# A graph-network kernel: the counting front of its edge sort is rebuilt, the weights and first indices of both convolutions are loaded one stage earlier, and long operations of the send stage are split

**Profile.** How to read it: one execution, slowest core, us unless ns; L and a number is a source line. 1 busy time by engine, 2 the same in 40 slices (tenths; PEclk the granted TensorE clock), 3 DMA queues, 4 the chain that set the end, 5 groups by cost and what they waited for, 6 DMA issues and landing times. The chain is left out here.

```text
span 3183.7 us, 44274 instructions
## 1 busy us (share of the span) xinstructions
PE 1870.7 (59%) x12429; PEld 1390.2 (44%) x12429; DVE 1768.8 (56%) x5444; ACT 570.7 (18%) x1494; POOL 2063.5 (65%) x2016
## 2 busy tenths in 40 slices
PE   4410000135444444427999999999985566666666
PEld 3310000034444444424555556666654455555555
DVE  6997666613333333335767666656547556666664
ACT  3200000010000000002232232233211222222221
POOL 4277777767777777768766666556300777777774
PEclk9999999999999999999999999999965778777887
DMA  4333322000000000012211212111200111111111
GB/s 181 92 113 94 92 80 77 4 4 15 15 14 15 15 15 15 13 40 64 55 44 44 53 32 54 42 42 43 46 1 7 24 18 17 18 17 18 18 18 14
DMA packets 111352, 125.73 MB, mean 39 GB/s; under 512 B 56588, under 2 KB 86587, under 8 KB 111164
## 3 DMA queue, kind: packets, MB, share of 16 engines
q1 hardware_dynamic: 41112, 74.95, 7.8%
q0 software_dynamic: 62944, 36.28, 7.5%
q10 hardware_dynamic: 7232, 13.85, 1.2%
HBM read 99.76 MB, written 27.73 MB: 40 GB/s over the span
## 5 line engine op out<-in xcount | busy, mean ns | idle before, releaser
L1232 POOL DMA_INDIRECT mid_rows<-h1rows,mid_index x525 | 536.1, 1021 | 319.8 <-ACT mid_index L1243 163.4
L1882 POOL DMA_INDIRECT last_rows<-node,last_index x525 | 517.9, 986 | 296.7 <-issue 156.0
L878 POOL DMA_INDIRECT drows<-load,posd x525 | 527.5, 1005 | 167.2 <-issue 159.6
L471 POOL DMA_INDIRECT slots<-rec,srow x392 | 413.9, 1056 | 182.2 <-issue 126.4
L1310 PE MATMUL mid_bank<-mid_sums,w 125*64 125x126 f32 x3200 | 458.7, 472 | 7.4 <-ACT mid_sums L1272 7.4
L1947 PE MATMUL last_bank<-last_mixed,last_bas 128*125 128x192 f32 x1050 | 294.9, 457 | 239.7 <-DVEq L2026 239.7
L936 PE MATMUL send_bank<-oh,bas 128*126 128x6 f32 x1050 | 228.0, 357 | 314.7 <-DVE bas L1009 314.7
L1299 PE MATMUL mid_bank<-mid_mixed,mid_bas 128*125 128x384 f32 x1050 | 352.8, 492 | 62.1 <-DMA w<-in_L_gnn_stn_w_dram 59.1
L1947 PEld LDWEIGHTS last_bank<-last_mixed,last_bas 128*125 128x125 f32 x1050 | 262.9, 275 | 270.4 <-issue 248.0
L936 PEld LDWEIGHTS send_bank<-oh,bas 128*126 128x126 f32 x1050 | 225.8, 336 | 333.0 <-DVE bas L1009 333.0
L1310 PEld LDWEIGHTS mid_bank<-mid_sums,w 125*64 125x64 f32 x3200 | 286.9, 164 | 172.7 <-ACT mid_sums L1272 15.4
(11 more groups left out here) (301 smaller groups left out, 2348.8 us busy)
## 6 DMA issues: line engine op xcount, KB each, us to landing
blkrow<-key_rows SPq DMA_DIRECT2D x28, 896.0 KB
drow<-drows SPq DMA_DIRECT2D x26, 798.0 KB
lorow<-key_rows SPq DMA_DIRECT2D x28, 525.0 KB
drows<-empty_d ACTq DMA_DIRECT2D x1, 10773.0 KB, 70.4
drows<-load,posd POOLq DMA_INDIRECT x525, 2.1
mid_rows<-h1rows,mid_index POOLq DMA_INDIRECT x525
last_rows<-node,last_index POOLq DMA_INDIRECT x525, 2.5
slots<-rec,srow POOLq DMA_INDIRECT x392
```

Source lines behind the costliest of these rows:

```text
L471: nc.gpsimd.indirect_dma_start(slots_dram[:, :], bass.IndirectOffsetOnAxis(ap=srow[h][:, t:t + 1], axis=0), rec[h][:, t, :], None, bounds_ ...
L878: nc.gpsimd.indirect_dma_start(drows_dram[:, :], bass.IndirectOffsetOnAxis(ap=posd[g][:, b:b + 1], axis=0), load[g][:, b, :], None, bounds ...
L1232: nc.gpsimd.indirect_dma_start(rows[g][:, b, :], None, h1_dram[:, :], bass.IndirectOffsetOnAxis(ap=t.index[g][:, b:b + 1], axis=0)).then_i ...
L1882: nc.gpsimd.indirect_dma_start(rows[g][:, b, :], None, node3_dram[:, :], bass.IndirectOffsetOnAxis(ap=t.index[g][:, b:b + 1], axis=0)).the ...
```

**Old kernel.**

| what | before |
| --- | --- |
| time, median of 3 | 3,180.99 us (3,178.23 to 3,183.8) |
| profiled execution | 3,185.46 us, span 3,183.7 us |
| busy: GpSimd / TensorE / VectorE / ScalarE | 65% / 59% / 56% / 18% |
| scatters of the sort (392) | 413.9 us busy, 182.2 us idle before them |
| scatters of the send stage (525) | 527.5 us busy, 167.2 us idle before them |
| gathers of the middle stage (525) | 536.1 us busy, 319.8 us idle before them |
| gathers of the last stage (525) | 517.9 us busy, 296.7 us idle before them |
| granted TensorE clock, whole run | 0.926 |

**Task.**

```python
edge_index = jnp.stack([src, dst])
h = jnp.maximum(_layernorm(x, axis=-1), 0.0)
x = x + _L0_gnn_ref(h, W_gat, attn_l, attn_r, W_ih, W_hh, b_ih, b_hh, src, dst)
h = jnp.maximum(_layernorm(x, axis=-1), 0.0)
x = x + _L1_gnn_ref(h, edge_index, edge_attr_3, stn1_w, ..., conv_w, conv_b)

def spline_conv(x, row, col, basis, idx, W, b):          # K = 125 weight matrices
    z = jnp.einsum('ni,kio->nko', x, W).reshape(N * K, Fout)
    gathered = z[col[:, None] * K + idx]
    msg = jnp.einsum('es,eso->eo', basis, gathered)      # 8 corners an edge
    out = jax.ops.segment_sum(msg, row, num_segments=N)
    deg = jax.ops.segment_sum(jnp.ones_like(msg[:, 0]), row, num_segments=N)
    return out / jnp.maximum(deg, 1.0)[:, None] + b
```

**Modification.** In the sort, the number and one-hot arrays become 16-bit, with the tile index innermost, so that VectorE compares a stored grid (`iota_t`) with a broadcast row; ScalarE and GpSimd make no one-hots any more. All groups of the first key array are counted before those of the second, and between the second's one-hots VectorE does the first's running counts and the first group's compare-and-sum (`same_before`). The fills of the empty tables move from ScalarE's queue to SyncE's, behind the loads of the first rows. In the ranking one long compare is cut into four. In the send stage the table product is cut into three and the basis product into three pieces. Slots, indices and weights for the first section of the middle and of the last stage go into tiles that outlive a stage (`k.slot`, `k.index`, `k.w`) and are loaded one stage earlier; the clears of the accumulators move behind the first basis work of each stage.

```diff
         lo = [sb(f"lo{k}", [EP, ET], F32) for k in range(2)]
-        hi = [sb(f"hi{k}", [EP, ET], F32) for k in range(2)]
+        lo16 = [sb(f"lo16{k}", [EP, ET], BF16) for k in range(2)]
+        hi = [sb(f"hi{k}", [EP, ET], BF16) for k in range(2)]
...
+        iota_t = sb("iota_t", [EP, LO, GT], BF16)
...
-        oh_lo = [[sb(f"oh_lo{k}{h}", [EP, GT, LO], BF16) for h in range(2)] for k in range(2)]
-        oh_hi = [[sb(f"oh_hi{k}{h}", [EP, GT, HI], BF16) for h in range(2)] for k in range(2)]
+        oh_lo = [sb(f"oh_lo{h}", [EP, LO, GT], BF16) for h in range(2)]
+        oh_hi = [sb(f"oh_hi{h}", [EP, HI, GT], BF16) for h in range(2)]
...
+            def load_rows(g, h):
+                for k in range(2):
+                    sp.dma_start(blkrow[k][h][:, :], bcast_rows(2 * k, g, EP)).then_inc(rows_in[h], 16)
+                    sp.dma_start(lorow[k][h][:, :], bcast_rows(2 * k + 1, g, LO)).then_inc(rows_in[h], 16)
...
-            prep_sync(sp)
-
             for a in range(4):
                 sp.wait_ge(rowT_set, a + 1)
                 sp.dma_start(rows_dram[a, :].rearrange("(q r x) -> r q x", q=4, x=EP),
                              rowT[:, a, :].rearrange("r (q x) -> r q x", q=4)).then_inc(rowT_out[a], 16)
             for a in range(4):
                 sp.wait_ge(rowT_out[a], 16)
-            sp.sem_inc(rows_used, 2)
-            with sp.Fori(0, NG // 2) as i:
+            for h in range(2):
+                load_rows(h, h)
+            sp.wait_ge(empties_set, 5)
+            sp.dma_start(slots_dram[0:FIXED * SROWS, :].rearrange("(s p b) w -> p s (b w)", p=P, b=BPC),
+                         empty_s[:, :, :].rearrange("p b w -> p (b w)").unsqueeze(1)
+                         .to_broadcast([P, FIXED, BPC * SREC])).then_inc(tables_empty, 16)
+            sp.dma_start(drows_dram[0:FIXED * SROWS, :].rearrange("(s p b) w -> p s (b w)", p=P, b=BPC),
+                         empty_d[:, :, :].rearrange("p b w -> p (b w)").unsqueeze(1)
+                         .to_broadcast([P, FIXED, BPC * DREC])).then_inc(tables_empty, 16)
+            prep_sync(sp)
+            with sp.Fori(1, NG // 2) as i:
                 for h in range(2):
-                    sp.wait_ge(rows_used, i * 2 + (h + 1))
-                    for k in range(2):
-                        sp.dma_start(blkrow[k][h][:, :], bcast_rows(k, i * 2 + h, EP)).then_inc(rows_in[h], 16)
-                        sp.dma_start(lorow[k][h][:, :], bcast_rows(2 + k, i * 2 + h, LO)).then_inc(rows_in[h], 16)
+                    sp.wait_ge(rows_used, i * 2 + (h - 1))
+                    load_rows(i * 2 + h, h)
...
-            act.wait_ge(empties_set, 5)
-            act.dma_start(slots_dram[0:FIXED * SROWS, :].rearrange("(s p b) w -> p s (b w)", p=P, b=BPC),
-                          empty_s[:, :, :].rearrange("p b w -> p (b w)").unsqueeze(1)
-                          .to_broadcast([P, FIXED, BPC * SREC])).then_inc(tables_empty, 16)
-            act.dma_start(drows_dram[0:FIXED * SROWS, :].rearrange("(s p b) w -> p s (b w)", p=P, b=BPC),
-                          empty_d[:, :, :].rearrange("p b w -> p (b w)").unsqueeze(1)
-                          .to_broadcast([P, FIXED, BPC * DREC])).then_inc(tables_empty, 16)
...
-            def one_hots(g, h):
-
-                act.wait_ge(apart_set, g + 1)
-                rest = oh_lo[1][h][:, GD:GT, :]
-                nc.scalar.activation(rest, rest, ACT.Square).then_inc(apart_step, 1)
-                act.wait_ge(apart_step, g + 1)
-                nc.scalar.activation(rest, rest, ACT.Relu, bias=1.0, scale=-1.0)\
-                    .then_inc(lo1_set, 1)
-
...
+            def counts_out(k, g, h):
+                act.wait_ge(hist_done, g + (k * NG + 1))
+                nc.scalar.copy(hist[k][:, :, bass.ds(g * GT, GT)],
+                               bank[4 + h][0:LO, 0:GT * HI].rearrange("l (t h) -> l h t", h=HI)).then_inc(hist_used, 1)
+
+            for k in range(2):
+                with act.Fori(0, NG // 2) as i:
+                    for h in range(2):
+                        counts_out(k, i * 2 + h, h)
...
-            def distances(g, h):
-                nc.gpsimd.tensor_tensor(
-                    oh_lo[1][h][:, GD:GT, :], iota_f[0:EP, 0:LO].unsqueeze(1).to_broadcast([EP, GT - GD, LO]),
-                    lo[1][:, bass.ds(g * GT + GD, GT - GD)].unsqueeze(2).to_broadcast([EP, GT - GD, LO]),
-                    ALU.subtract).then_inc(apart_set, 1)
...
-            with pe.Fori(0, NG // 2) as i:
-                for h in range(2):
-                    pe.wait_ge(lohi_set, i * 2 + (h + 1))
-                    pe.wait_ge(hist_used, i * 2 + (h + 1))
-                    for k in range(2):
+            for k in range(2):
+                with pe.Fori(0, NG // 2) as i:
+                    for h in range(2):
+                        pe.wait_ge(lohi_set, i * 2 + (k * NG + h + 1))
+                        pe.wait_ge(hist_used, i * 2 + (k * NG + h + 1))
                         for t in range(GT):
-                            if k == 1 and t == GD:
-                                pe.wait_ge(lo1_set, i * 2 + (h + 1))
-                            last = nc.tensor.matmul(bank[4 + 2 * k + h][0:LO, t * HI:(t + 1) * HI],
-                                                    oh_lo[k][h][:, t, :], oh_hi[k][h][:, t, :], start=True, stop=True)
-                    last.then_inc(hist_done, 1)
+                            last = nc.tensor.matmul(bank[4 + h][0:LO, t * HI:(t + 1) * HI],
+                                                    oh_lo[h][:, :, t], oh_hi[h][:, :, t], start=True, stop=True)
+                        last.then_inc(hist_done, 1)
...
+            link(nc.vector.tensor_copy(iota_t[:, :, :],
+                                       iota_f[0:EP, 0:LO].unsqueeze(2).to_broadcast([EP, LO, GT])))
...
+                link(nc.vector.tensor_copy(lo16[k][:, :], lo[k][:, :]))
...
-            def one_hots(g, h):
-                for k, n in enumerate((GT, GD)):
-                    nc.vector.tensor_tensor(
-                        oh_lo[k][h][:, 0:n, :], iota_f[0:EP, 0:LO].unsqueeze(1).to_broadcast([EP, n, LO]),
-                        lo[k][:, bass.ds(g * GT, n)].unsqueeze(2).to_broadcast([EP, n, LO]), ALU.is_equal)
-                    last = nc.vector.tensor_tensor(
-                        oh_hi[k][h][:, :, :], iota_f[0:EP, 0:HI].unsqueeze(1).to_broadcast([EP, GT, HI]),
-                        hi[k][:, bass.ds(g * GT, GT)].unsqueeze(2).to_broadcast([EP, GT, HI]), ALU.is_equal)
-                last.then_inc(lohi_set, 1)
-
-            for h in range(2):
-                one_hots(h, h)
-            with dve.Fori(1, NG // 2) as i:
-                for h in range(2):
-                    dve.wait_ge(hist_done, i * 2 + (h - 1))
-                    one_hots(i * 2 + h, h)
-
+            def one_hots(k, g):
+                h, at = g % 2, slice(g * GT, (g + 1) * GT)
+                if k * NG + g >= 2:
+                    dve.wait_ge(hist_done, k * NG + g - 1)
+                nc.vector.tensor_tensor(oh_lo[h][:, :, :], iota_t[:, :, :],
+                                        lo16[k][:, at].unsqueeze(1).to_broadcast([EP, LO, GT]), ALU.is_equal)
+                nc.vector.tensor_tensor(oh_hi[h][:, :, :], iota_t[:, 0:HI, :],
+                                        hi[k][:, at].unsqueeze(1).to_broadcast([EP, HI, GT]), ALU.is_equal)\
+                    .then_inc(lohi_set, 1)
+
+            def places_in_chunk(k):
+                floor_div(bc[k][:, :], lo[k][:, :], LPC)
 ...
+            def running_counts(k, h):
+                return nc.vector.tensor_tensor_scan(pref[k][:, h, 1:ET + 1], hist[k][:, h, :], zeros[:, :], 0.0,
+                                                    ALU.add, ALU.add)
+
+            def same_before(k, h, t, block):
+
+                row = blkrow[k][h][:, t * EP:(t + 1) * EP]
+                return nc.vector.scalar_tensor_tensor(row, row, block, ltri[:, :], ALU.is_equal, ALU.mult,
+                                                      accum_out=in_tile[k][:, t:t + 1])
+
+            for g in range(NG):
+                one_hots(0, g)
+                if g == 4:
+                    places_in_chunk(0)
+                if g == 9:
+                    places_in_chunk(1)
...
+            EARLY = 2 * GT // (NG - HI)
+            for g in range(NG):
+                one_hots(1, g)
+                if g < HI:
+                    if g == 0:
+                        dve.wait_ge(hist_used, NG + 2)
+                    last = running_counts(0, g)
+                else:
+                    if g == HI:
+                        dve.wait_ge(rows_in[0], 64)
+                    for n in range((g - HI) * EARLY, (g - HI + 1) * EARLY):
+                        last = same_before(n // GT, 0, n % GT, blk[n // GT][:, n % GT:n % GT + 1])
+            link(last)
+            dve.wait_ge(hist_used, 2 * NG + 2)
+            for h in range(HI):
+                last = running_counts(1, h)
+            link(last)
```

(154 more changed lines are left out.)

80 lines of the change are left out of this document (18 added, 62 removed).

**Outcome.** Run time stayed within half a per cent, down by 0.34%.

The changed kernel takes 3,172.31 us (median of 8 runs, 3,166.56 to 3,175.91) against 3,182.23 us before: a ratio of 0.9966, interval 0.9957 to 0.9975. It is 10 us faster where 71 us were forecast.

What follows compares the result with a forecast made beforehand. GpSimd's indirect DMAs bound sort, send and last stage, TensorE the middle; front 53 us (87 - 39 - 5 + 10), middle 7, last 3, shorter operations 8: 71 us off 3,181, forecast 3,110 us, range 3,086 to 3,142.

Steps and rivals of the forecast that it cites:

- the price of the counting: Sort's front: TensorE's 784 counting matmuls need 53.4 us, mostly hidden by moved counting work; 5 us allowed for VectorE's waiting.
- The second key array: Sort's front: with the table fill behind the row loads, work on it starts near 15 us instead of 25.30: 10 us.
- VectorE's one-hots: Sort's front: dense 16-bit one-hots at 1.4 us a pair, 39 us for 28 pairs, instead of 87 us.
- The two convolution stages: Middle and last stage: earlier loads of slots, indices and weights save about 7 us and 3 us at their starts.
- Shorter VectorE operations: Sort and send: shorter VectorE operations lengthen fewer scatters, 8 us saved; the least certain term.
- The strongest way to the other side: Sort: fill behind row loads lands only near 230 us, GpSimd waits, kernel takes 3,225 us; slower overall given 0.03.
- The second way: Sort's front: one-hots keep the old rate, so the front gives some 30 us less; no chance of its own given.

**Why the prediction was wrong.**

**The main cause: TensorE became the bound of the sort's front, because its weights are read at a step of 56 bytes.** The step that failed is the price of the counting. The prediction took the 53.4 us that the 784 counting matmuls needed before as what they would need after, and allowed VectorE 5 us of waiting for them. But the change turned the one-hots round, with the tile index innermost, so that VectorE could compare dense 16-bit rows; the 75 weights of a tile (the wide one-hot, which TensorE loads before it streams the 7-wide one, its moving operand) then lie 28 elements apart. The matmuls took 112.5 us, 143 ns each instead of 68, back to back at the full granted clock, and VectorE waited 41 us for them. With only the weights copied into dense order the matmuls took 56.8 us; with only the small moving operand dense, 112.5 us. With the weights 8 bytes apart instead of 56 they took 58.4 us, VectorE waited 5.8 us, the first scatter came at 128.03 us instead of 172.44, and the kernel took 3,124.7 us instead of 3,172.3. That is 47.6 of the 62 us by which the forecast of 3,110 us was missed.

The Trainium skill (Advanced Engine Details and Errata, section SBUF Cachelines) says that SBUF has lines of 16 bytes, and that at least two accesses to a line are needed to hide the latency. The runs agree: at 8 bytes two weights share a line and the matmuls take 58.4 us; at 56 bytes none do, and they take 112.5 us. Steps between the two were not tried, so the runs show the cost of the step, and that lines of 16 bytes are its reason they do not show.

**A second cause, hidden behind the first: a transfer that comes earlier collides with one on the path.** The prediction had the first scatter follow from VectorE's chain alone and put nothing down for the last small fill of the empty tables, 399 KB, which can be issued only when the number of sections is known, and for which the scatters wait too. Before the change it was issued at 146.62 us, and VectorE then still had about 20 us of work to the first group's record, most of it that group's compares. With the compares moved ahead, the fill was issued at 159.36 us, and the record was ready 4.8 us later, at 164.14 us. The same move hands the first group's row buffers back sooner, and SyncE at once loads 2.8 MB of rows for the third group, at 159.17 us; before, those loads were issued at 161.87 us, after the fill had landed. The fill now took 11.7 us instead of 3.9, and the first scatter came at 172.44 us. With the row loads held back until the fill had landed, the fill took 3.0 us, the first scatter came at 165.07 us and the kernel took 3,162.3 us. With this and the weights 8 bytes apart together the first scatter came at 121.95 us and the kernel took 3,119.7 us.

**The second key array.** The prediction expected VectorE to start on it near 15 us, freed from the large table fill that shared the DMA engines with its load. It was worked on at 20.28 us instead of 25.30: 5 us of the 10 came. The first 20 us after the change (length, busy us of PE, PEld, DVE, ACT and POOL, granted clock, DMA share, GB/s):

```profile
0.00:20.00 20.00, 1.91 (x8) 1.46 (x8) 5.32 (x9) 2.46 (x3) 5.04 (x27) 1.00 0.06 21
```

And before:

```profile
0.00:20.00 20.00, 1.06 (x4) 0.66 (x4) 2.62 (x7) 0.19 (x1) 4.43 (x24) 1.00 0.43 129
```

With the fill gone the DMA engines were busy 6% of the time, and VectorE still waited for the array's load. So the sharing cost at most these 5 us, and the rest of the wait is the load's own; what sets its pace was not tried.

**VectorE's one-hots.** Forecast at 39 us, measured at 35.0 + 7.1 = 42.1 us of work. The rate held: half the rate of the row that the forecast started from (3,584 elements in 1.16 us) gives 1.36 us for the large one-hot and 1.49 us for a pair, 42 us for 28 pairs, where the forecast had put 1.4 us for a pair. This term had only ceased to be the bound. With both causes mended the first scatter came 45 us sooner than before, against the 53 us forecast; the second key array accounts for 5 us of the difference and the one-hots for 3.

**The two convolution stages.** Forecast at 7 and 3 us. The start of the middle stage came 4.0 us sooner, and 4.4 us more were won up to the last stage's first gather, 2.9 us of them between the store of the node rows (2,457.43 us before, 2,449.33 us after) and that gather (2,468.45 and 2,457.50 us). So the middle stage brought 5.5 us and the start of the last 2.9: right in place and nearly in size. With the old sort put back and these loads kept, the kernel was at 0.9972 of the one before (interval 0.9962 to 0.9982), as good as all of the measured gain (0.9966).

**Shorter VectorE operations.** Forecast at 8 us for sort and send together. In the sort the 392 scatters took 9.2 us less from first to last: 27 of them had lasted 1.45 us or more, and 2 do now. In the send stage nothing came: 1,005 ns a scatter before and after, and 686.1 and 686.6 us from the first to the last. The sum was right, its place half wrong. With the old sort put back 24 such long scatters were there again; that the pieces of the compare made the difference in the sort was not tried alone.

**The rivals.** The strongest way to the other side was that the large fills, queued behind the row loads, would land late and hold up the scatters. They did no harm: the larger landed 53.3 us after its issue at 48.98 us, well before the first scatter. The fill that did hold up the scatters, for 8 us, was another and smaller one. The second way, one-hots at the old rate, would have given 30 us less and set the upper end of the range, 3,142 us; VectorE's rate came out as forecast, and the kernel ended above that range because TensorE's rate did not.

**What to carry to other kernels.**

When a layout is turned round for one engine, price the engine that reads it next: a step of 56 bytes between weights doubled the time of TensorE's matmuls here (112.5 us against 53.4), and a short inner run of four 16-bit elements kept both engines fast (58.4 us of matmuls, 1.25 us a compare). A stage's bound has to be looked for again after each cut, with the new access patterns and not with the old durations. And whatever hands a buffer back sooner starts a transfer sooner: look at what is on the path at that moment. Work that is moved ahead may also have been hiding something: here it was the wait for a fill.

**What the runs showed of the hardware that was not expected.**

ScalarE pays for a step too: where it copied the weights into dense order, its copy of 2,100 16-bit elements at 56 bytes took 3.85 us, 1.8 ns each against 1.39 us, 1.0 ns each, in the kernel before for a pass over 1,425 dense ones with another function. VectorE pays for a step on the way out: the same compare of 196 elements took 0.25 us with a dense 16-bit result and 0.92 us with one written at a step of 14 bytes, as it was where only the 7-wide operand was made dense for TensorE.

The ranking's matmuls, with 128 dense weights, run much faster than the counting ones with 75. A stretch of the kernel before (length, busy us of PE, PEld, DVE, ACT and POOL, granted clock, DMA share, GB/s):

```profile
160.00:180.00 20.00, 3.15 (x112) 3.06 (x112) 18.72 (x101) 0.00 (x0) 10.26 (x9) 1.00 0.48 148
```

That is 28 ns each, against 68 for the counting matmuls of the same kernel. The Trainium skill (TensorE: Matmul & The Clock Gate, section Weight-path perf modes) says that weights of 128 columns which aren't fp32 load in a faster way; the row agrees, though these matmuls also contract 75 rows instead of 128, and the number of columns was not varied alone.

In the profiled execution of the changed kernel TensorE's granted clock fell from 1.00 (2.4 GHz) to 0.50 (1.2 GHz) in the send stage. It had been 1.00 while TensorE was busy without a gap from 25 to 138 us, while it was busy 13% of the time from 160 to 703 us, and while it was idle from 703 to 715 us; it fell between 722 and 726 us, after TensorE had been busy again for most of the time from 715 us on. The stretch of send's scatters there (same columns):

```profile
719.50:1406.10 686.60, 318.98 (x1269) 283.00 (x1268) 233.73 (x716) 43.69 (x127) 526.83 (x524) 0.50 0.08 18
```

From the first to the last scatter that stage took 686.1 us at a clock of 1.00 before, and 686.6 us here, so the lower clock cost nothing in this stage, which GpSimd bounds. What set it off is open, and it differs between executions of one kernel: the mean clock was 0.817 in this one and 0.925 to 0.931 in the seven others of the changed kernel, and among 13 further runs of the kernel before four had 0.704 to 0.706, with times of 3,180.3 to 3,183.2 us among 3,179.1 to 3,188.4.
